# Key weights in one load, the second rotation ahead of key centring, and two more fill products

### What is the reference?

```python
def attn(resid, W_Q, W_K, W_V, W_O, b_Q, b_K, b_V, b_O):      # resid = layernorm(x)
    q = einsum('bpd,hde->bphe', resid, W_Q) + b_Q             # 16 heads of 128
    k = einsum('bpd,hde->bphe', resid, W_K) + b_K
    v = einsum('bpd,hde->bphe', resid, W_V) + b_V
    q, k = rotary(q), rotary(k)
    scores = where(causal, q @ k.T / sqrt(128), 0)
    w = sign(scores) * exp(abs(scores) - max(abs(scores)))
    return (w / (sum(abs(w)) + 1e-6)) @ v @ W_O + b_O

def xattn(...):
    ...
    kx, vx = split(einsum('bsi,oi->bso', ctx, w_kv_x))        # 8 groups of 128, 1500 tokens
    kx = layernorm_per_head(kx) * kxln_w + kxln_b
    ...

x = x + attn(layernorm(x)); x = x + xattn(layernorm(x), ctx); x = x + ffn(layernorm(x))
```

### Which lines change?

The key weights (1 MB) come in one transfer, issued after the fourth projection's weights; before, they came in two of 512 KB, the first issued ahead of those weights and the second behind the first context part. The centring of the first quarter of the key weights, its split and the first split of the context move in the list behind the rotation of chunk 1 (the first keys). TensorE gets three fill products in place of one between turning x and the first projection.

```diff
--- before.py
+++ after.py
@@ -78,7 +78,7 @@
 
 NW = 4
 FIRST_ADDED, ADDED_RUN = 6, 3
-FILL = (6, 1, 6, 10, 3)
+FILL = (6, 3, 6, 10, 3)
 KEY_STAGES = 3
 NQB = 4
 
@@ -316,15 +316,15 @@
 A_UNIT_PARTS = ((2, 3.05, 3.15), (12, 4.05, 11.89), (10, 12.44, 15.89))
 A_POWER_LAG = 4.82
 
-A_CONTEXT = {"key_centre": (2.06, 3.07, 3.25, 3.3), "key_hi": (2.2, 3.2, 3.4, 3.6), "key_lo": (2.8, 3.2, 3.5, 3.55)}
+A_CONTEXT = {"key_centre": (3.07, 3.08, 3.25, 3.3), "key_hi": (3.1, 3.2, 3.4, 3.6), "key_lo": (3.11, 3.2, 3.5, 3.55)}
 A_SCALES = 6.4
 A_PART_LAGS = {"ctx_hi": -2.39, "ctx_lo": 0.16}
-A_FIRST_PARTS = {"ctx_hi": (2.9, 4.3), "ctx_lo": (2.95, 4.4)}
+A_FIRST_PARTS = {"ctx_hi": (3.09, 4.3), "ctx_lo": (3.095, 4.4)}
 A_TURN_KEYS = {"keys_turn": 4.97, "keys_turn_read": 4.84}
 
 A_FIRST_LOADS = {"x": -20, "biases": -18.9, "rotations": -17, "masks": -12, "vectors": 0.3, "out_bias": 0.35}
 A_FIRST_WEIGHTS = (-19, -18, -16.5, -15)
-A_KEY_LOADS = (-16, -13)
+A_KEY_LOAD = -14.5
 A_WEIGHT_LEAD = 3.83
 A_BIAS_LOADS = (3.65, 6.5)
 A_OUT_LOADS = (1.3, 7.1, 8.43, 14.53)
@@ -367,7 +367,7 @@
 
     steps = [(time, name, 0) for name, time in A_FIRST_LOADS.items()]
     steps += [(c - A_WEIGHT_LEAD, "weights", c) for c in range(NW, NA + NW)]
-    for name, times in (("weights", A_FIRST_WEIGHTS), ("keys", A_KEY_LOADS), ("context", A_PART_LOADS), ("out", A_OUT_LOADS), ("bias_rows", A_BIAS_LOADS)):
+    for name, times in (("weights", A_FIRST_WEIGHTS), ("keys", (A_KEY_LOAD,)), ("context", A_PART_LOADS), ("out", A_OUT_LOADS), ("bias_rows", A_BIAS_LOADS)):
         steps += [(time, name, n) for n, time in enumerate(times)]
     return in_order(steps)
 
@@ -398,7 +398,7 @@
 
         rows_loaded = [sig(f"bias_rows_loaded{n}") for n in range((NA - FIRST_ADDED) // ADDED_RUN)]
         loaded, x_loaded, b_loaded = k.loaded, sig("x_loaded"), k.b_loaded
-        wk_loaded = [sig(f"wk_loaded{kc}") for kc in range(KC)]
+        wk_loaded = sig("wk_loaded")
         tables_loaded = sig("tables_loaded")
         wo_loaded = k.wo_loaded
         pool_step = sig("pool_step")
@@ -450,7 +450,7 @@
                 if step == "weights":
                     load_weights(sp, k, n)
                 if step == "keys":
-                    sp.dma_start(wk_raw[:, n], k.d_ctx_wk[:, n]).then_inc(wk_loaded[n], 16)
+                    sp.dma_start(wk_raw, k.d_ctx_wk).then_inc(wk_loaded, 16)
                 if step == "context":
                     keys.load(sp, n)
                 if step == "out":
@@ -554,7 +554,7 @@
             for step, n in order:
                 if step == "key_centre":
 
-                    dve.wait_ge(wk_loaded[n % KC], 16)
+                    dve.wait_ge(wk_loaded, 16)
                     heads, total = wk_quarter(wk_raw, n).rearrange("p (h e) -> p h e", h=HC), w_total[:, n % KC, :]
                     link(dve.tensor_reduce(total, heads, AX_X, ALU.add))
                     dve.scalar_tensor_tensor(heads, total.unsqueeze(2).to_broadcast([128, HC, D]), -1.0 / D, heads,
```

### What did one profiled run look like?

How to read it: one execution, slowest core, us unless ns; L and a number is a source line. 1 busy time by engine, 2 the same in 40 slices (tenths; PEclk the granted TensorE clock), 3 DMA queues, 4 the chain that set the end, 5 groups by cost and what they waited for, 6 DMA issues and landing times.

```text
span 375.2 us, 6005 instructions; the slowest of 8 cores (373.3 to 375.2 us)
## 1 busy us (share of the span) xinstructions
PE 361.1 (96%) x2092; PEld 299.2 (80%) x2092; DVE 234.8 (63%) x598; ACT 200.9 (54%) x410; POOL 118.6 (32%) x112
## 2 busy tenths in 40 slices
PE   6989999998999999989999999999999999999996
PEld 4356677886756676668879999997999999999995
DVE  2598877653594658783754455436542747678986
ACT  1356465642857776674777557448654684231110
POOL 2404745666446463683003012003030036200000
PEclk9999999999999999999999999999999999999999
DMA  6997291710763321027696514332627145799920
GB/s 182 308 269 215 45 302 36 273 58 0 155 166 115 123 88 56 1 84 153 142 230 178 140 59 123 85 82 64 137 59 240 53 145 170 200 317 331 338 86 12
DMA packets 21277, 54.56 MB, mean 145 GB/s; under 512 B 2848, under 2 KB 8096, under 8 KB 21120
## 3 DMA queue, kind: packets, MB, share of 16 engines
q1 hardware_dynamic: 21248, 54.18, 50.2%
HBM read 53.96 MB, written 0.21 MB: 144 GB/s over the span
## 4 chain that ended last, share of the span: by engine, by line
PE 82%; DVE 6%; ACT 4%; POOL 3%; DMA 2%; issue 2%; SPq 0%; ACTq 0%; DVEq 0%; POOLq 0%
PE banks L1482 16%; PE banks L216 14%; PE banks L1455 14%; PE banks L1729 8%; PE banks L1466 5%; PE banks L649 4%; PE banks L1738 4%; PE banks L996 4%; PE banks L687 2%; POOL krs L192 2%; DMA w<-w_dram 2%; PE banks L1493 1%; PE banks L1508 1%; PE banks L681 1%; PE banks L1509 1%
## 5 line engine op out<-in xcount | busy, mean ns | idle before, releaser
L1394 DVE TENSOR_TENSOR PT_lo<-banks,PT_hi 125x512 fp32r<-125x512 f32 x42 | 27.8, 686 | 36.8 <-ACT PT_hi L1298 36.8
L1482 PE MATMUL banks<-PT_hi,c_c_hi 125*128 125x256 f32 (+1 forms) x144 | 44.4, 308 | 0.2 <-issue 0.2
L1298 ACT ACTIVATE PT_hi<-banks 125x512 fp32r<-125x512 f32 x42 | 23.9, 596 | 37.3 <-PE banks L1466 37.3
L1482 PE MATMUL banks<-PT_lo,c_c_hi 125*128 125x256 f32 (+1 forms) x144 | 43.3, 300 | 0.0
L1482 PE MATMUL banks<-PT_hi,c_c_lo 125*128 125x256 f32 (+1 forms) x144 | 43.3, 300 | 0.0
L200 DVE TENSOR_REDUCE kss<-sq 125x4 f32<-125x512 f32 x48 | 32.3, 680 | 9.6 <-ACT sq L174 9.4
L174 ACT ACTIVATE sq<-banks 125x512 f32<-125x512 f32 x48 | 28.6, 599 | 17.6 <-PE banks L216 17.4
L1355 POOL TENSOR_TENSOR c_c_lo<-sq,c_c_hi 125x768 fp32r<-125x768 f32 x8 | 14.7, 1846 | 72.6 <-ACT c_c_hi L1331 72.6
L192 POOL TENSOR_TENSOR krs<-kss,mhalf 125x16 f32<-125x16 f32 x12 | 35.7, 2973 | 1.0
L1455 PE MATMUL banks<-cT_hi,q_hi 128*128 128x500 f32 x84 | 34.2, 408 | 0.0
L1455 PE MATMUL banks<-cT_hi,q_lo 128*128 128x500 f32 x84 | 32.9, 391 | 0.0
(11 more groups left out here) (280 smaller groups left out, 863.7 us busy)
## 6 DMA issues: line engine op xcount, KB each, us to landing
w<-w_dram SPq DMA_DIRECT2D x24, 512.0 KB, 6.5
stageT<-ctxT_dram SPq DMA_DIRECT2D x15, 250.0 KB, 5.8
w_in_q<-w_dram SPq DMA_DIRECT2D x7, 512.0 KB, 8.0
d_w<-w_dram SPq DMA_DIRECT2D x14, 256.0 KB, 13.6
d_w<-w_dram SPq DMA_DIRECT2D x6, 512.0 KB, 15.7
sq<-ctx_dram SPq DMA_DIRECT2D x8, 375.0 KB
stageT<-proj_w_dram SPq DMA_DIRECT2D x9, 256.0 KB, 3.6
spare<-attn_wo_dram SPq DMA_DIRECT2D x4, 512.0 KB, 7.7
```

What stands on the lines that cost most here:

```text
L1298: act.activation(k.PT_hi[0:TT_C, SLOT_OF[i], 4 * r:4 * r + 4, :], turned_at(i, r), ACT.Copy).then_inc(PT_hi_done, 1)
L1394: dve.tensor_tensor(k.PT_lo[0:TT_C, at[0], at[1], :], turned_at(i, r), k.PT_hi[0:TT_C, at[0], at[1], :].bitcast(F32), ALU.subtract).then_i ...
L1482: ins = pe.matmul(mixed_at(n, kc), c[:, j, kc * 128:(kc + 1) * 128], p[0:TT_C, slots(n), j, :], start=j == 0 and t == 0, stop=j == NT_C - ...
```

### What were the times without the change?

| what | value |
|---|---|
| median of 3 runs | 376.94 us (376.85 to 377.71) |
| profiled execution, its own time | 376.99 us |
| its span, slowest core (core 4) | 375.2 us; cores 373.3 to 375.2 us |
| TensorE busy in the span | 361.1 us (96%) |
| VectorE, ScalarE, GpSimd busy | 234.8 (63%), 200.9 (54%), 118.6 us (32%) |
| granted clock | 0.995 to 1.0 on every core |

### What happened to the run time?

Change in run time: +0.29%.

| | before | after |
|---|---|---|
| device time, median of 14 runs each, side by side | 377.31 us | 378.59 us |
| ratio after / before, 95% interval | | 1.0029 (1.0019 to 1.0039) |
| profiled execution, its own time | 376.99 us | 377.6 us |
| its span, slowest core | 375.2 us (core 4) | 375.8 us (core 1) |
| cores whose mean granted clock is 0.995 | 3 of 8 | 6 of 8 |

A forecast was written before the change was run, and what follows sets the result against it. The attention start, the first 27 us, was taken to wait for the clock, transfers and VectorE, with TensorE almost gapless late in the span. Gains of 0.3 + 0.5 us made 0.8 us, giving 376.1 us, range 375.1 to 377.3.

The forecast's parts named there:

- What is won in the first 27 us reaches the end: Attention start: time won there should reach the kernel's end, since TensorE has little idle time behind it.
- The fill products are worth 0.3 us: Ahead of the first projection: two more fill a 0.87 us gap, winning some 0.4 us, perhaps delaying it 0.1 us.
- The fourth projection gets its weights earlier: Fourth projection, which waited 2.33 us on core 7: weights come earlier with 512 KB of key weights moved from in front.
- The second rotation finishes about 2 us earlier: VectorE: with the first centring (0.61 + 0.70 us) no longer ahead, the second rotation should finish about 2 us earlier.
- The second low part starts 0.5 us earlier: VectorE, behind serial centrings, splits and subtractions: the second low part, at 21.87 us before, starts about 0.5 us earlier.
- The later key load costs little: Key weights: the whole load lands later than its first half did, but is wanted only about 17.4 us.
- The sum, 0.8 us: Whole kernel: 0.3 + 0.5 us gained, less on cores whose first projection already ran at full rate.
- The strongest way to the other side: Key load lands after 19 us on a slow core, centring starts 2 us late: 378.2 us; chance of slower 0.13.

The follow-up runs named there:

- the kernel before with its own waits filled: The kernel before plus four fill products ahead of the fourth projection and four ahead of the first keys' turn; ratio 0.9987 (0.9955 to 1.0019).

### Why was the prediction wrong?

It forecast 376.1 us beside 376.94 us, a gain of 0.8 us; measured were 378.59 us beside 377.31 us, a loss (ratio 1.0029, 1.0019 to 1.0039).

The main cause is TensorE's granted clock. The change brings the fourth projection and the first keys' turn forward by 2 to 4 us on a core such as core 7, but the second key product, and with it all that follow, hardly at all (20.55 us instead of 20.61 us), so TensorE's idle time is collected in one place: 1.7 to 2.1 us, one product, and 1.0 to 1.4 us. At its end the granted clock fell to 0.50, the lower of its two levels (1.2 and 2.4 GHz), for some 3.4 us on six of eight cores (three of eight before). The key products at that clock, eight of twelve on core 7, started 0.43 us apart instead of 0.23 us, and they set the time of everything that follows. The proof is the changed kernel with thirteen products that nobody reads in those two waits and nothing else altered: no core of its profile lost its clock in the first 28 us, and the time was 376.82 us, ratio to the kernel before 0.9989 (0.9976 to 1.0003). The Trainium skill, "TensorE: Matmul & The Clock Gate", section "Part 1: The HAM clock gate (the "warmup" mystery)", says that a gate passes half or all of the clock's pulses according to how busy TensorE has lately been; the 0.50 behind the waits, and its absence when they are filled, agree with that.

Point by point:

- *What is won in the first 27 us reaches the end.* Right, for losses as well. From the start of the second unit of key products (at 25 to 28 us) to the end, all cores of both kernels take 347.6 to 348.3 us.
- *The fill products are worth 0.3 us.* Not borne out. Before, two cores in the profiled execution had a first projection of 3.73 us, one of 3.72 and one of 3.41 us; after, only one had 3.70 us. But with one fill product put back the changed kernel kept a ratio of 1.0041 (1.0025 to 1.0057), not to be told from 1.0029.
- *The fourth projection gets its weights earlier.* Right: waits of 0.5 to 2.8 us on seven cores before, none after. It was no gain, as TensorE only arrived earlier at a wait for something else.
- *The second rotation finishes about 2 us earlier.* Right: on core 7 it ended at 15.4 us instead of 17.9 us.
- *The second low part starts 0.5 us earlier.* Too small: on core 7 it was ready at 21.09 us (18.90 + 2.19) instead of 22.35 us (21.66 + 0.69), 1.3 us earlier. What I left out are the first high and the first low part. The high part was ready at 16.6 us before and at 18.9 us after, as ScalarE now makes it behind the copy of the turned keys and the split of the context. The low part needs it, stands behind both centrings and takes 1.6 us beside a GpSimd subtraction (0.69 us before): it was ready at 17.3 us before and at 20.5 us after. Before, both were there long before TensorE was; now TensorE waits for both. With the new order put into the kernel before and nothing else changed, the wait for the high part was the same 1.66 us on all eight cores, and the ratio 1.0076 (1.0051 to 1.0101).
- *The later key load costs little.* In the changed kernel it was so: centring started at 15.4 to 17.0 us and waited 0.3 to 1.2 us for the load where it waited. With the old order put back and the one load kept, the load is harmful: TensorE waited 2.4 to 4.8 us ahead of the first keys' turn, and the ratio was 1.0056 (1.0040 to 1.0073).
- *The sum, 0.8 us.* This is the step that failed. It added up waits and took every key product at the rate that it had before, so it had no term for a fall of the clock; measured on core 7, the fall cost 1.6 us between the second key product and the second unit (27.49 - 20.55 us, against 25.75 - 20.38 us with both waits filled). On the two cores that kept their clock the second key unit started at 25.2 us, on the other six at 27.1 to 28.2 us; before, the eight had 25.4 to 26.9 us. And the kernel's time is that of the slowest of eight cores: in 11 of 12 counted runs of the changed kernel some core had a mean clock of 0.991, which is two losses of 1.7 us, and in 7 of 30 of the kernel before.
- *The strongest way to the other side was key weights landing after 19 us, for 378.2 us.* The time was nearly met, the mechanism not: the key weights were there at 16.2 us on core 7, and the latest centring of any core started at 17.0 us.

The kernel before also loses 1.7 us of clock on three cores, as on core 7 between 16 and 20 us, behind waits of 2.33 to 2.80 us for the fourth weights (the five cores whose longest wait there was 1.72 us or less kept it). But there VectorE's second low part, ready at 22.35 us, set the time of the products behind: the second key unit started at 26.69 us on core 7 and at 26.89 us on core 4, which kept its clock. So on core 7 the loss cost next to nothing. Over 30 runs, for which only the mean clocks are known and not the place of the loss, it looks cheap rather than free: cores at 0.995 had a median span of 374.6 us, those at 0.999 and 1.000 of 373.9 us; in the changed kernel it was 375.2 and 373.3 us.

What stays open: how much the change would bring with the clock kept in both kernels. With both filled the second key unit starts at the same time (medians of 25.8 us), which speaks against a gain, but the ratio of the kernel before with its own waits filled, 0.9987 (0.9955 to 1.0019), is too wide to tell. No run tried a ScalarE that splits the key weights ahead of the copy of the turned keys, which might shorten the first wait. Nor is it known why equal waits have unequal ends: two cores of the changed kernel had the same 1.66 and 0.99 us, and one lost its clock and the other did not.

### What carries over to other kernels?

When a change brings work on TensorE forward, look at what it will wait for next, and add up the idle time that comes together there: waits of 1.7 and 1.0 us with one product between them lost the clock for 3.4 us here, and what counts is what runs in that time. Ask of every engine in that chain, also of one that is mostly idle, in which order it takes its steps. Where such a wait can't be removed, put products that nobody reads into it, up to its length; here thirteen of them took the ratio to the kernel before from 1.0029 to 0.9989, which leaves no loss. With eight cores, price the share of cores that lose the clock, as the slowest one sets the time.

### What did the hardware show that I had not expected?

Which cores lose their clock changes from run to run, and equal waits do not decide it. Cores 1 and 3 of the changed kernel had the same waits ahead of the key products (1.66 and 0.99 us), and their second key units started at 28.19 and 25.20 us. Of these 3.0 us, 1.6 us were there before the waits (the first key product at 19.88 and 18.30 us), and 1.4 us are the clock's.

In the first 28 us of these profiles the loss comes in pieces of 1.7 us, one or two. With one fill product ahead of the first projection, five of eight cores stood at 0.50 for 6.8 us, twice as long as others, such as core 1, though TensorE was busy there from 21 us on:

```profile
18.00:20.00 2.00, 0.49 (x1) 0.90 1.03 332
20.00:21.00 1.00, 0.09 (x1) 0.50 1.05 333
21.00:22.00 1.00, 1.00 (x3) 0.50 1.21 258
...
25.00:26.00 1.00, 1.00 (x5) 0.50 0.89 311
26.00:28.00 2.00, 2.00 (x11) 0.90 0.80 308
```

So did two cores with the old order put back and the one load kept. On all seven the clock fell 0.8 to 1.7 us before TensorE had its next product; in every single stretch of these profiles it fell while TensorE was busy or at most 0.6 us before its next product.

A granted clock of 1.00 does not mean full rate in the first microseconds: on core 1 after, the first projection's four products took 3.70 us from 7.31 us on, twice the 1.88 us of the next four, and neither those rows nor the stretch show a clock below 1.00.

With the first of the two waits filled alone, the profile has a third value: about 0.81 from 16 to 19 us on the four cores of one die. The Trainium skill, "TensorE: Matmul & The Clock Gate", section "Seeing it yourself", tells of a peak-current limiter that takes a whole die to 13/16 of the clock; 13/16 is 0.81, and the rows agree in the value and in its lying on one die.
